# A quantised dense layer on one Trainium2 core: the products of the last third move from GpSimd to VectorE, one rounding moves to ScalarE

## The chip, the core and the metric

The program runs on one core of a Trainium2 chip. TensorE (PE) does matrix products, VectorE (DVE), ScalarE (ACT) and GpSimd (POOL) do elementwise work, SyncE (SP) issues transfers. The metric is device microseconds of one execution, as the median of several runs.

## The reference, cut to what matters

Two transformer layers over x of shape (8, 256, 128). The first has a cross attention and a dense layer whose weights and activations are quantised; the second has an mLSTM cell and four experts that are attentions. Only the dense layer is touched by the change:

```python
def act_qdq(x):                       # one scale for the whole tensor
    qmax = 2.0 ** (ACT_BITS - 1) - 1.0
    scale = jnp.maximum(jnp.max(jnp.abs(x)) / qmax, 1e-12)
    return jnp.clip(jnp.round(x / scale), -qmax - 1.0, qmax) * scale
...
def fixed_qdq_u16(x):
    scale = 1.0 / 65536.0
    return jnp.clip(jnp.round(x / scale), 0.0, 65535.0) * scale
```

In words: gate and up are two products of the quantised input with 4-bit weights, 2,048 tokens by 384 features; gate is quantised, its sigmoid is quantised to 16 bits, sigmoid times gate is the gated value, which is quantised again; quantised up times quantised gated value is quantised and goes through the down product. Every act_qdq needs the largest magnitude of the whole tensor before any value can be rounded, so the stages stand one behind the other.

## The kernel before, in words

The program is a list of blocks, each with one instruction stream for every engine and a barrier at its end: weights, cross attention, dense layer (ffn, lines 1107 to 1325), mLSTM, expert attentions. Nothing reorders the streams; an engine runs its own in the order in which it is written and waits on semaphores.

In ffn the 384 features lie as three chunks of 128 (FC = 3, LAST is the third), features across the 128 partitions and 2,048 tokens along each. The arrays up, gate and tmp are three thirds of one tile named region, so nearly every row of this stage reads region<-region, 128x2048 a chunk. Rounding is done by adding and subtracting a large constant (MAGIC), and the sigmoid is rounded by adding and subtracting SIG.

The stage around the change runs like this. VectorE takes up's peak, gets up's scale by a short exchange with TensorE (scale_vector: maximum, scale, reciprocal, lines 1097 to 1103), and then makes the gated values:

- first product: tmp = (tmp - SIG) * gate, in one instruction for chunks 0 and 1 on VectorE (L1291). For the third chunk ScalarE subtracts SIG (L1221) and GpSimd multiplies (L1236).
- peaks of the three chunks (chunk_peaks, L1256, reductions on VectorE); the third one waits for GpSimd (semaphore last_v).
- scale of the gated values, again by scale_vector.
- rounding of the gated values: three instructions on VectorE (rounded, L1262), the third chunk first.
- second product: tmp = (tmp - MAGIC) * up for chunks 0 and 1 on VectorE (L1302). For the third chunk ScalarE subtracts MAGIC (L1230) and GpSimd multiplies (L1238).
- peaks again (L1256), the third again behind GpSimd; then the scale of the products (L1306 to L1311), rounding and scaling by halves (L1262, L1266), the down product on TensorE (L1202) and the residual sum (L1322).

Beside the first product and its peaks ScalarE rounds up in two passes (L1224 and L1228, three instructions each); VectorE waits for the end of these (up_n) ahead of the second product.

Of the kernel before, what the change touches and what calls it, by code (L numbers as in the profile page):

```python
# [17 lines left out]
ALU = mybir.AluOpType  # L18
ACT = mybir.ActivationFunctionType
# [15 lines left out]
FC = F // P  # L35
# [4 lines left out]
MAGIC = 1.5 * 2.0 ** 23  # L40
# [1037 lines left out]
SCALE_STEPS = 3  # L1078
# [28 lines left out]
def ffn(nc, t):  # L1107
# [5 lines left out]
    gate, up, tmp = (t.region[:, n * FC * TOK:(n + 1) * FC * TOK] for n in range(3))  # L1113
    at = lambda x, f: x[:, f * TOK:(f + 1) * TOK]
    X_Q, GATE_Q, UP_Q, GATED_Q, O_Q = range(5)
    with ExitStack() as c:
# [3 lines left out]
        magic = sb("f_magic", [P, 1])  # L1120
        unit, top_o = sb("f_unit", [P, 1]), sb("f_top_o", [P, 1])
        shared = dict(top=sb("f_top", [1, 1]), scale=sb("f_scale", [P, 5]),
                      inv=sb("f_inv", [P, 5]))
# [49 lines left out]
        place = lambda x, f, n: x[:, f * TOK + n * CH:f * TOK + (n + 1) * CH]  # L1173
        NTL = len(tiles)
        LAST = FC - 1
        off, last_v = t.sem("f2_off"), t.sem("f2_last")
        SIG = 192.0
        with nc.Block() as block:
            @block.tensor
# [27 lines left out]
            @block.scalar  # L1207
            def _(act):
                def sigmoid(f):
                    act.wait_ge(steps["gate_n"], FC + f + 1)  # L1210
                    act.activation(at(tmp, f), at(gate, f), ACT.Sigmoid).then_inc(steps["sig"], 1)

                for i in range(2 * NTL):
                    act.wait_ge(mm_done, i + 1)
                    act.activation(place(gate if i < NTL else up, *tiles[i % NTL]), banks[i % len(banks)], ACT.Copy
                                   ).then_inc(out_done, 1)
                    if i - NTL in (6, 8, 10):
                        sigmoid((i - NTL - 6) // 2)

                act.wait_ge(steps["gated_v"], FC)  # L1220
                act.activation(at(tmp, LAST), at(tmp, LAST), ACT.Copy, bias=-SIG).then_inc(off, 1)  # L1221
                act.wait_ge(q.v_done, peak_at(1) + SCALE_STEPS)
                for f in (LAST, *range(LAST)):
                    act.activation(at(up, f), at(up, f), ACT.Identity, bias=magic[:, :], scale=inv[:, UP_Q:UP_Q + 1]  # L1224
                                   ).then_inc(steps["up_n"], 1)
                for k, f in enumerate((LAST, *range(LAST))):
                    act.wait_ge(steps["up_n"], k + 1)
                    act.activation(at(up, f), at(up, f), ACT.Copy, bias=-MAGIC).then_inc(steps["up_n"], 1)  # L1228
                act.wait_ge(steps["int_n"], 1)
                act.activation(at(tmp, LAST), at(tmp, LAST), ACT.Copy, bias=-MAGIC).then_inc(off, 1)  # L1230

            @block.gpsimd
            def _(pool):

                pool.wait_ge(off, 1)
                pool.tensor_tensor(at(tmp, LAST), at(tmp, LAST), at(gate, LAST), ALU.mult).then_inc(last_v, 1)  # L1236
                pool.wait_ge(off, 2)
                pool.tensor_tensor(at(tmp, LAST), at(up, LAST), at(tmp, LAST), ALU.mult).then_inc(last_v, 1)  # L1238

            @block.vector  # L1240
            def _(v):
                def tile_peaks(first, x):
                    for i, tile in enumerate(tiles):
                        v.wait_ge(out_done, first + i + 1)
                        v.tensor_reduce(peak[:, first + i:first + i + 1], place(x, *tile), AX_X, ALU.max,
                                        apply_absolute_value=True).then_inc(peak_done, 1)

                v.memset(magic[:, :], MAGIC)

                def chunk_peaks(x, done, n, counted, products):  # L1250
                    for f in range(FC):
                        if f == LAST:
                            v.wait_ge(last_v, products)
                        else:
                            v.wait_ge(done, n + f + 1)
                        v.tensor_reduce(peak[:, f:f + 1], at(x, f), AX_X, ALU.max, apply_absolute_value=True  # L1256
                                        ).then_inc(peak_done, 1)
                    v.wait_ge(peak_done, counted + FC)

                def rounded(x, factor, done):  # L1260

                    v.tensor_scalar(x, x, factor, MAGIC, ALU.mult, ALU.add).then_inc(done, 1)  # L1262

                def scaled(x, col, end):

                    v.tensor_scalar(x, x, MAGIC, scale[:, col:col + 1], ALU.subtract, ALU.mult).then_inc(end, 1)  # L1266

                tile_peaks(0, gate)
                v.wait_ge(peak_done, NTL)
                v.tensor_reduce(peaks[:, 0:1], peak[:, 0:NTL], AX_X, ALU.max).then_inc(q.v_done, 1)  # L1270
                scale_vector(v, t, q, GATE_Q, peak_at(0), 2 * 0)
                for f in range(FC):
                    rounded(at(gate, f), inv[:, GATE_Q:GATE_Q + 1], steps["gate_n"])
                for f in range(FC):
                    v.wait_ge(steps["gate_n"], f + 1)
                    scaled(at(gate, f), GATE_Q, steps["gate_n"])
                tile_peaks(NTL, up)
                v.wait_ge(peak_done, 2 * NTL)
                v.tensor_reduce(peaks[:, 1:2], peak[:, NTL:2 * NTL], AX_X, ALU.max).then_inc(q.v_done, 1)


                def sigmoid_to_16(part):
                    for f in ((LAST,), range(LAST))[part]:
                        v.wait_ge(steps["sig"], f + 1)
                        v.tensor_scalar(at(tmp, f), at(tmp, f), SIG, SIG + 65535.0 / 65536.0, ALU.add, ALU.min
                                        ).then_inc(steps["gated_v"], 1)

                scale_vector(v, t, q, UP_Q, peak_at(1), 2 * 1, sigmoid_to_16)
                v.wait_ge(steps["gated_v"], FC)
                for f in range(LAST):  # L1290
                    v.scalar_tensor_tensor(at(tmp, f), at(tmp, f), SIG, at(gate, f), ALU.subtract, ALU.mult  # L1291
                                           ).then_inc(steps["gated_v"], 1)
                chunk_peaks(tmp, steps["gated_v"], FC, 2 * NTL, 1)
                v.tensor_reduce(peaks[:, 2:3], peak[:, 0:FC], AX_X, ALU.max).then_inc(q.v_done, 1)  # L1294
                scale_vector(v, t, q, GATED_Q, peak_at(2), 2 * 2)

                for f in (LAST, *range(LAST)):
                    rounded(at(tmp, f), inv[:, GATED_Q:GATED_Q + 1], steps["int_n"])
                v.wait_ge(steps["up_n"], 2 * FC)
                for f in range(LAST):  # L1300
                    v.wait_ge(steps["int_n"], f + 2)
                    v.scalar_tensor_tensor(at(tmp, f), at(tmp, f), MAGIC, at(up, f), ALU.subtract, ALU.mult  # L1302
                                           ).then_inc(steps["o_v"], 1)
                chunk_peaks(tmp, steps["o_v"], 0, 2 * NTL + FC, 2)

                v.tensor_tensor(unit[:, :], scale[:, UP_Q:UP_Q + 1], scale[:, GATED_Q:GATED_Q + 1], ALU.mult).then_inc(o_scale, 1)  # L1306
                v.tensor_reduce(top_o[:, :], peak[:, 0:FC], AX_X, ALU.max).then_inc(o_scale, 1)
                v.wait_ge(o_scale, 2)
                v.tensor_tensor(peaks[:, 3:4], top_o[:, :], unit[:, :], ALU.mult).then_inc(q.v_done, 1)
                scale_vector(v, t, q, O_Q, peak_at(3), 2 * 3)  # L1310
                v.tensor_tensor(unit[:, :], unit[:, :], inv[:, O_Q:O_Q + 1], ALU.mult).then_inc(o_scale, 1)  # L1311
                v.wait_ge(o_scale, 3)
                half_chunk = lambda f, half: at(tmp, f)[:, half * TOK // 2:(half + 1) * TOK // 2]
                rounded(half_chunk(0, 0), unit[:, :], steps["o_v"])
                for k, where in enumerate(halves):
                    if k + 1 < len(halves):
                        rounded(half_chunk(*halves[k + 1]), unit[:, :], steps["o_v"])
                    v.wait_ge(steps["o_v"], LAST + k + 1)
                    scaled(half_chunk(*where), O_Q, steps["o_n"])
                for g in range(len(banks)):  # L1320
                    v.wait_ge(down_done, g + 1)
                    v.tensor_tensor(t.x[:, 4 * g:4 * g + 4, :], t.x[:, 4 * g:4 * g + 4, :],  # L1322
                                    banks[g].rearrange("p (n d) -> p n d", d=D), ALU.add).then_inc(x_done, 1)
# [564 lines left out]
```

## Time and profile before

| what | value |
|---|---|
| median of 3 runs | 944.25 us (941.45, 944.25, 945.15) |
| the profiled execution, its own time | 940.6 us |
| its span from first to last instruction | 938.8 us |
| busy share of the span: PE, DVE, ACT, POOL | 78%, 73%, 55%, 26% |
| mean granted TensorE clock | 0.86 of full |

The profiled execution is 3.65 us under the median. Times in the rows are microseconds from the first instruction. A record of an engine can overlap the next one of the same engine by some 0.08 us, so distances between starts are what adds up. The dense layer's quantised middle lies between 230 and 286 us.

### The profile page before, as it was taken

The numbers are of one execution on the slowest core, as the hardware profiler recorded it, in microseconds if no ns is written. First come the engines' busy times: TensorE is split into PE (matmuls) and PEld (weight loads), VectorE is DVE, ScalarE is ACT, GpSimd is POOL, SyncE is SP. The second block draws the span as 40 slices with busy tenths as digits, with TensorE's granted clock in tenths as the row PEclk, the third lists the DMA queues.
The fourth block names the chain that finished last, engine by engine and source line by source line (L and its number), as shares of the span: only waits on it lengthen the run. The fifth ranks groups of instructions, "written<-read, shape, count | busy, mean of one in ns | idle before, by whom it ended". The sixth has DMA issues, their size and how long they took to land.

```text
span 938.8 us, 20281 instructions
## 1 busy us (share of the span) xinstructions
PE 731.9 (78%) x7105; PEld 369.0 (39%) x7105; DVE 682.6 (73%) x1413; ACT 515.1 (55%) x647; POOL 243.3 (26%) x220
## 2 busy tenths in 40 slices
PE   3499999675046105883699999999999999999997
PEld 3234444232044004661234444444444444444443
DVE  7678885378976063886478888888888888888861
ACT  3216777426604032444217777777777677777675
POOL 3423310000324000334332332332232233233200
PEclk9658999878557556996559999999999999999998
DMA  6122210000003892000212221221212212222200
GB/s 175 40 64 68 56 54 3 1 0 0 0 1 40 95 112 35 4 3 1 64 51 59 68 63 53 71 56 52 74 52 60 66 54 59 65 61 56 71 3 6
DMA packets 82267, 44.98 MB, mean 48 GB/s; under 512 B 11432, under 2 KB 79592, under 8 KB 82218
## 3 DMA queue, kind: packets, MB, share of 16 engines
q1 hardware_dynamic: 82218, 44.33, 20.6%
q8 instruction: 30, 0.49, 0.3%
q14 instruction: 19, 0.16, 0.1%
HBM read 4.30 MB, written 1.25 MB: 6 GB/s over the span
## 4 chain that ended last, share of the span: by engine, by line
PE 36%; DVE 8%; issue 5%; ACT 2%; SPq 1%; DVEq 0%; DMA 0%; POOL 0%; ACTq 0%
PE ps_av L833 12%; PE ps_sc L802 8%; DVE row_max L936 6%; PE ps_mx L817 3%; PE ps_pj L769 3%; PE ps_pj L790 2%; PE ps_pj L781 2%; ACT attn_av L875 2%; PE ps_pj L791 2%; PE ps_pj L761 1%; DVE attn_o L956 1%; PE ps_pj L770 1%; DVE rden L954 1%; SPq L1027 1%; PE ps_pj L754 1%
## 5 line engine op out<-in xcount | busy, mean ns | idle before, releaser
L936 DVE TENSOR_REDUCE row_max<-ps_mx 128x2 f32<-128x512 f32 x640 | 407.9, 683 | 87.3 <-PE ps_mx L817 82.7
L924 ACT ACTIVATE prob<-ps_sc 128x1024 f32<-128x1024 f32 x320 | 328.1, 1025 | 150.5 <-PE ps_sc L802 148.6
L817 PE MATMUL ps_mx<-region 62*128 62x256 bf16 x1280 | 227.4, 288 | 13.4 <-DVE row_max L936 10.9
L833 PE MATMUL ps_av<-prob,v_aug 128*32 128x256 f32 x2560 | 205.8, 393 | 11.5 <-ACT attn_av L875 10.1
L802 PE MATMUL ps_sc<-region 64*128 64x256 bf16 x1280 | 205.6, 275 | 0.0
L802 PEld LDWEIGHTS ps_sc<-region 64*128 64x128 bf16 x1280 | 96.4, 94 | 138.0 <-issue 100.5
L1008 POOL TENSOR_TENSOR unit_work<-unit_work,zero_col 128x512 bf16<-128x512 f32 x40 | 41.6, 1040 | 371.4 <-ACT unit_work L905 371.4
L817 PEld LDWEIGHTS ps_mx<-region 62*128 62x128 bf16 x1280 | 87.2, 96 | 59.9 <-DVE row_max L936 44.0
L833 PEld LDWEIGHTS ps_av<-prob,v_aug 128*32 128x32 f32 x2560 | 51.4, 108 | 71.1 <-issue 49.0
L1713 DVE TENSOR_TENSOR prob<-ps_mx,region 128x384 f32<-128x384 f32 x64 | 33.8, 552 | 28.4 <-PE ps_mx L1597 20.9
L1010 POOL TENSOR_TENSOR unit_work<-unit_work 128x512 f32<-128x512 f32 x40 | 47.3, 1184 | 3.1
L1014 POOL TENSOR_TENSOR unit_work<-unit_work 128x512 bf16<-128x512 f32 x40 | 46.7, 1167 | 3.1
L886 ACT ACTIVATE v_aug<-ps_pj 128x256 f32<-128x256 f32 x40 | 15.2, 380 | 54.5 <-PE ps_pj L781 54.5
L1664 ACT ACTIVATE region<-ps_sc 128x768 f32<-128x768 f32 x32 | 25.2, 812 | 34.8 <-PE ps_sc L1588 31.1
L1012 POOL TENSOR_TENSOR unit_work<-unit_work,zero_col 128x512 bf16<-128x512 f32 x40 | 42.0, 1050 | 3.1
L769 PE MATMUL ps_pj<-wo_T,attn_oT 128*128 128x128 f32 x160 | 40.3, 335 | 1.1 <-ACT attn_oT L882 1.1
L954 DVE RECIPROCAL rden<-ps_pj 128x32 f32<-128x32 f32 x40 | 14.0, 349 | 32.1 <-PE ps_pj L754 32.1
L1584 PE MATMUL ps_sc<-v_aug 96*128 96x256 bf16 x64 | 18.5, 289 | 20.5 <-DMA v_aug<-mlstm_rows 20.0
L978 DVE SCALAR_TENSOR_TENSOR x_normed<-ps_pj,w_tok,x_normed 128x128 f32 (+1 forms) x64 | 19.5, 347 | 18.8 <-PE ps_pj L770 18.4
L1085 PE MATMUL ps_pj<-ident,f_peaks 128*1 128x128 f32 x4 | 1.4, 348 | 39.4 <-DVE f_peaks L1294 17.6
L903 ACT ACTIVATE unit_work<-ps_pj,bq_col 128x256 f32<-128x256 f32 x40 | 19.0, 475 | 21.3 <-PE ps_pj L791 19.5
L769 PEld LDWEIGHTS ps_pj<-wo_T,attn_oT 128*128 128x128 f32 x160 | 24.6, 194 | 13.0 <-ACT attn_oT L882 10.2
(257 smaller groups left out, 978.5 us busy)
## 6 DMA issues: line engine op xcount, KB each, us to landing
region<-unit_work SPq DMA_DIRECT2D x480, 64.0 KB
region<-unit_work SPq DMA_DIRECT2D x12, 512.0 KB, 13.8
region<-max_split SPq DMA_DIRECT2D x80, 8.0 KB
out<-x_normed SPq DMA_DIRECT2D x8, 128.0 KB, 1.8
region<-ctx_tok_T SPq DMA_DIRECT2D x24, 8.0 KB
prob<-in_L_ffn_wq SPq DMA_DIRECT2D x1, 256.0 KB, 3.1
prob<-in_L_ffn_wk SPq DMA_DIRECT2D x1, 256.0 KB, 3.9
wv_T<-in_L_ffn_wv SPq DMA_DIRECT2D x1, 256.0 KB, 4.2
```

The costliest lines, as they stand in the source:

```text
L769: pe.matmul(dst, t.oT[:, k * P:(k + 1) * P], t.wo[:, w, :], start=True, stop=False)
L802: mm = pe.matmul(t.ps_sc[:, s % 2, hl * S:(hl + 1) * S], t.ks[low:low + ROWS, columns(j, at + k * P, P)], t.qs[low:low + ROWS, columns(j, ...
L817: mm = pe.matmul(t.ps_mx[:, half % 2, hl * S:(hl + 1) * S], t.qs[low:low + MAX_ROW, columns(j2, at + qt * P, P)], t.ks[low:low + MAX_ROW, ...
L833: mm = pe.matmul(t.ps_av[hl * QUAD:(hl + 1) * QUAD, g // 2 * S:(g // 2 + 1) * S], v_aug, t.prob[:, s % 4, hl * S:(hl + 1) * S], start=(odd ...
L924: act.activation(t.prob[:, s % 4, :], t.ps_sc[:, s % 2, :], ACT.Exp).then_inc(prob, 1)
L936: v.tensor_reduce(t.mx[:, j % 2, o, 2 * pair:2 * pair + 2, qt], t.ps_mx[:, half % 2, :].rearrange("p (h k) -> p h k", h=2), AX_X, ALU.max) ...
L1008: pool.tensor_tensor(part(0), src, zeros, ALU.add).then_inc(split_1, 1)
L1010: pool.tensor_tensor(t.rest[:, :, :], src, part(0), ALU.subtract).then_inc(split_r, 1)
L1012: pool.tensor_tensor(part(1), t.rest[:, :, :], zeros, ALU.add).then_inc(split_2, 1)
L1014: pool.tensor_tensor(part(2), t.rest[:, :, :], part(1), ALU.subtract).then_inc(split_3, 1)
L1664: act.activation(dec[:, hp % 2, :, :], t.ps_sc[:, hp % 2, :].rearrange("p (h n) -> p h n", h=2)[:, :, 0:3 * P], ACT.Exp).then_inc(decay, 1)
L1713: v.tensor_tensor(cmat[:, h, :], t.ps_mx[:, h % 2, 0:3 * P], dec[:, h // 2 % 2, h % 2, :], ALU.mult).then_inc(prod, 1)
```

## The change

Both products of the third chunk join the loops on VectorE (three instructions where there were two), and GpSimd has no work in this block any more. ScalarE's two subtractions for that chunk (L1221, L1230) go, since VectorE's form of the product subtracts too. The rounding of the third chunk of the gated values moves from VectorE's three to one instruction on ScalarE, in the form that already rounds up (scale and bias from columns); it waits for the reciprocal of the scale, and VectorE waits for it (last_n) ahead of the third of its second products. Later semaphore counts follow.

```diff
         place = lambda x, f, n: x[:, f * TOK + n * CH:f * TOK + (n + 1) * CH]
         NTL = len(tiles)
         LAST = FC - 1
-        off, last_v = t.sem("f2_off"), t.sem("f2_last")
+        last_n = t.sem("f2_last_n")
         SIG = 192.0
         with nc.Block() as block:
             @block.tensor
@@ -1217,8 +1217,6 @@
                     if i - NTL in (6, 8, 10):
                         sigmoid((i - NTL - 6) // 2)
 
-                act.wait_ge(steps["gated_v"], FC)
-                act.activation(at(tmp, LAST), at(tmp, LAST), ACT.Copy, bias=-SIG).then_inc(off, 1)
                 act.wait_ge(q.v_done, peak_at(1) + SCALE_STEPS)
                 for f in (LAST, *range(LAST)):
                     act.activation(at(up, f), at(up, f), ACT.Identity, bias=magic[:, :], scale=inv[:, UP_Q:UP_Q + 1]
@@ -1226,16 +1224,9 @@
                 for k, f in enumerate((LAST, *range(LAST))):
                     act.wait_ge(steps["up_n"], k + 1)
                     act.activation(at(up, f), at(up, f), ACT.Copy, bias=-MAGIC).then_inc(steps["up_n"], 1)
-                act.wait_ge(steps["int_n"], 1)
-                act.activation(at(tmp, LAST), at(tmp, LAST), ACT.Copy, bias=-MAGIC).then_inc(off, 1)
-
-            @block.gpsimd
-            def _(pool):
-
-                pool.wait_ge(off, 1)
-                pool.tensor_tensor(at(tmp, LAST), at(tmp, LAST), at(gate, LAST), ALU.mult).then_inc(last_v, 1)
-                pool.wait_ge(off, 2)
-                pool.tensor_tensor(at(tmp, LAST), at(up, LAST), at(tmp, LAST), ALU.mult).then_inc(last_v, 1)
+                act.wait_ge(q.v_done, peak_at(2) + SCALE_STEPS)
+                act.activation(at(tmp, LAST), at(tmp, LAST), ACT.Identity, bias=magic[:, :],
+                               scale=inv[:, GATED_Q:GATED_Q + 1]).then_inc(last_n, 1)
 
             @block.vector
             def _(v):
@@ -1247,12 +1238,9 @@
 
                 v.memset(magic[:, :], MAGIC)
 
-                def chunk_peaks(x, done, n, counted, products):
+                def chunk_peaks(x, done, n, counted):
                     for f in range(FC):
-                        if f == LAST:
-                            v.wait_ge(last_v, products)
-                        else:
-                            v.wait_ge(done, n + f + 1)
+                        v.wait_ge(done, n + f + 1)
                         v.tensor_reduce(peak[:, f:f + 1], at(x, f), AX_X, ALU.max, apply_absolute_value=True
                                         ).then_inc(peak_done, 1)
                     v.wait_ge(peak_done, counted + FC)
@@ -1287,21 +1275,24 @@
 
                 scale_vector(v, t, q, UP_Q, peak_at(1), 2 * 1, sigmoid_to_16)
                 v.wait_ge(steps["gated_v"], FC)
-                for f in range(LAST):
+                for f in range(FC):
                     v.scalar_tensor_tensor(at(tmp, f), at(tmp, f), SIG, at(gate, f), ALU.subtract, ALU.mult
                                            ).then_inc(steps["gated_v"], 1)
-                chunk_peaks(tmp, steps["gated_v"], FC, 2 * NTL, 1)
+                chunk_peaks(tmp, steps["gated_v"], FC, 2 * NTL)
                 v.tensor_reduce(peaks[:, 2:3], peak[:, 0:FC], AX_X, ALU.max).then_inc(q.v_done, 1)
                 scale_vector(v, t, q, GATED_Q, peak_at(2), 2 * 2)
 
-                for f in (LAST, *range(LAST)):
+                for f in range(LAST):
                     rounded(at(tmp, f), inv[:, GATED_Q:GATED_Q + 1], steps["int_n"])
                 v.wait_ge(steps["up_n"], 2 * FC)
-                for f in range(LAST):
-                    v.wait_ge(steps["int_n"], f + 2)
+                for f in range(FC):
+                    if f == LAST:
+                        v.wait_ge(last_n, 1)
+                    else:
+                        v.wait_ge(steps["int_n"], f + 1)
                     v.scalar_tensor_tensor(at(tmp, f), at(tmp, f), MAGIC, at(up, f), ALU.subtract, ALU.mult
                                            ).then_inc(steps["o_v"], 1)
-                chunk_peaks(tmp, steps["o_v"], 0, 2 * NTL + FC, 2)
+                chunk_peaks(tmp, steps["o_v"], 0, 2 * NTL + FC)
 
                 v.tensor_tensor(unit[:, :], scale[:, UP_Q:UP_Q + 1], scale[:, GATED_Q:GATED_Q + 1], ALU.mult).then_inc(o_scale, 1)
                 v.tensor_reduce(top_o[:, :], peak[:, 0:FC], AX_X, ALU.max).then_inc(o_scale, 1)
@@ -1315,7 +1306,7 @@
                 for k, where in enumerate(halves):
                     if k + 1 < len(halves):
                         rounded(half_chunk(*halves[k + 1]), unit[:, :], steps["o_v"])
-                    v.wait_ge(steps["o_v"], LAST + k + 1)
+                    v.wait_ge(steps["o_v"], FC + k + 1)
                     scaled(half_chunk(*where), O_Q, steps["o_n"])
                 for g in range(len(banks)):
                     v.wait_ge(down_done, g + 1)
```

VectorE, from up's scale to the end of the second peaks, before:

```order
L1103 RECIPROCAL f_inv<-f_scale 128x1
L1291 SCALAR_TENSOR_TENSOR region<-region 128x2048 x2
L1256 TENSOR_REDUCE f_peak<-region 128x1 x3
L1294 TENSOR_REDUCE f_peaks<-f_peak 128x1
L1097 TENSOR_REDUCE f_top<-ps_pj 1x1
L1101 TENSOR_SCALAR f_scale<-ps_pj 128x1
L1103 RECIPROCAL f_inv<-f_scale 128x1
L1262 TENSOR_SCALAR region<-region,f_inv 128x2048 x3
L1302 SCALAR_TENSOR_TENSOR region<-region 128x2048 x2
L1256 TENSOR_REDUCE f_peak<-region 128x1 x3
```

VectorE, the same place, after:

```order
L1103 RECIPROCAL f_inv<-f_scale 128x1
L1279 SCALAR_TENSOR_TENSOR region<-region 128x2048 x3
L1244 TENSOR_REDUCE f_peak<-region 128x1 x3
L1282 TENSOR_REDUCE f_peaks<-f_peak 128x1
L1097 TENSOR_REDUCE f_top<-ps_pj 1x1
L1101 TENSOR_SCALAR f_scale<-ps_pj 128x1
L1103 RECIPROCAL f_inv<-f_scale 128x1
L1250 TENSOR_SCALAR region<-region,f_inv 128x2048 x2
L1293 SCALAR_TENSOR_TENSOR region<-region 128x2048 x3
L1244 TENSOR_REDUCE f_peak<-region 128x1 x3
```

Two products of 2,048 elements are added and one rounding is taken away; nothing else moves on this engine.

ScalarE, from the end of the first part of the layer to the end of its block, before:

```order
L1215 ACTIVATE region<-ps_sc 128x512
L1221 ACTIVATE region<-region 128x2048
L1224 ACTIVATE region<-region,f_magic,f_inv 128x2048 x3
L1228 ACTIVATE region<-region 128x2048 x3
L1230 ACTIVATE region<-region 128x2048
L1178 UNCONDITIONAL_BRANCH
```

ScalarE, the same place, after:

```order
L1215 ACTIVATE region<-ps_sc 128x512
L1222 ACTIVATE region<-region,f_magic,f_inv 128x2048 x3
L1226 ACTIVATE region<-region 128x2048 x3
L1228 ACTIVATE region<-region,f_magic,f_inv 128x2048
L1178 UNCONDITIONAL_BRANCH
```

The subtraction ahead of the rounding of up is gone, the one behind it is replaced by the rounding of the third chunk, and no table load is added. TensorE's and SyncE's instructions are the same as before; GpSimd's two products are gone from its stream.

## Rows read from the trace of the kernel before

**Rows 1.** Windows: length, busy us (instructions) by engine, PE clock, DMA share, GB/s.

```profile
core 0: us, PE busy (x) PEld busy (x) DVE busy (x) ACT busy (x) POOL busy (x), PEclk, DMA share, GB/s
...
230.00:250.00 20.00, 0.95 (x3) 0.58 (x3) 19.90 (x13) 13.27 (x7) 4.94 (x1) 0.50 0.00 0
250.00:267.00 17.00, 0.95 (x3) 0.57 (x3) 15.71 (x15) 1.91 (x1) 9.14 (x1) 0.50 0.00 0
```

**Rows 2.** Timeline at the first product: start, duration, engine, line, operation [idle before <-releaser].

```profile
234.36 1.91 ACT L1221 ACTIVATE region<-region 128x2048 f32<-128x2048 f32 x1 [5.35 <-DVE region L1285]
...
234.63 8.81 DVE L1291 SCALAR_TENSOR_TENSOR region<-region 128x2048 f32<-128x2048 f32 x2
236.18 6.05 ACT L1224 ACTIVATE region<-region,f_magic,f_inv 128x2048 f32<-128x2048 f32 x3
236.35 4.94 POOL L1236 TENSOR_TENSOR region<-region 128x2048 f32<-128x2048 f32 x1 [47.01 <-ACT region L1221]
242.13 5.50 ACT L1228 ACTIVATE region<-region 128x2048 f32<-128x2048 f32 x3
243.36 6.66 DVE L1256 TENSOR_REDUCE f_peak<-region 128x1 f32<-128x2048 f32 x3
```

**Rows 3.** By line: ns min/median/max, first and last start.

```profile
L1291 DVE SCALAR_TENSOR_TENSOR region<-region x2: 2291/4446/6602, 234.6 to 236.8; 128x2048 f32<-128x2048 f32 x2
...
L1302 DVE SCALAR_TENSOR_TENSOR region<-region x2: 2285/2286/2287, 255.6 to 257.8; 128x2048 f32<-128x2048 f32 x2
...
L1256 DVE TENSOR_REDUCE f_peak<-region x6: 2269/2276/2286, 243.4 to 264.5; 128x1 f32<-128x2048 f32 x6
...
L1224 ACT ACTIVATE region<-region,f_magic,f_inv x3: 2081/2082/2082, 236.2 to 240.1; 128x2048 f32<-128x2048 f32 x3
```

**Rows 4.** Timeline at the second product.

```profile
252.02 3.68 DVE L1262 TENSOR_SCALAR region<-region,f_inv 128x2048 f32<-128x2048 f32 x3
253.34 1.91 ACT L1230 ACTIVATE region<-region 128x2048 f32<-128x2048 f32 x1 [5.71 <-DVE region L1262]
255.33 9.14 POOL L1238 TENSOR_TENSOR region<-region 128x2048 f32<-128x2048 f32 x1 [14.04 <-ACT region L1230]
255.61 4.49 DVE L1302 SCALAR_TENSOR_TENSOR region<-region 128x2048 f32<-128x2048 f32 x2
260.01 6.77 DVE L1256 TENSOR_REDUCE f_peak<-region 128x1 f32<-128x2048 f32 x3
266.82 0.16 DVE L1306 TENSOR_TENSOR f_unit<-f_scale 128x1 f32<-128x1 f32 x1
```

**Rows 5.** Timeline behind the block's barrier, where GpSimd fills a tile.

```profile
286.29 3.51 POOL L1432 MEMSET v_aug<- 96x4096 f32 x1 [21.82 <-POOLq L1178]
286.31 3.90 ACT L1442 ACTIVATE prob<-ctx_tok_T 128x2048 f32<-128x2048 f32 x1 [31.05 <-PEq L1178]
...
289.06 0.77 DVE L551 TENSOR_SCALAR norm_rstd<-norm_moments 128x8 f32<-128x8 f32 x1
...
291.35 0.17 DVE L551 TENSOR_SCALAR norm_rstd<-norm_moments 128x8 f32<-128x8 f32 x1
```

**Rows 6.** Timeline: the down product and the last residual sum.

```profile
271.47 13.81 PE L1202 MATMUL ps_sc<-w_down_T,region 128*128 128x128 f32 x96 [2.85 <-DVE region L1266]
...
285.32 0.69 DVE L1322 TENSOR_TENSOR x_res<-x_res,ps_sc 128x512 f32<-128x512 f32 x1 [0.21 <-PE ps_sc L1202]
```

**Rows 7.** Windows of PE alone: length, busy us (instructions), granted clock, DMA share, GB/s.

```profile
277.00:278.00 1.00, 1.00 (x9) 0.77 0.00 0
...
294.00:295.00 1.00, 1.00 (x8) 0.73 0.00 0
```

**Rows 8.** Chain of waits in the expert attentions: start, duration, work.

```profile
469.18 1.15 PE ps_pj L781 x4
...
483.14 1.15 PE ps_pj L781 x4
...
497.16 0.64 PE ps_pj L781 x4
...
511.17 0.64 PE ps_pj L781 x4
```

## The prediction

> **What bounds the kernel now.** I read the windows first, to find which engine sets the length of the stretch that the change touches. From 230 to 250 us VectorE is busy for 19.90 of 20 us and from 250 to 267 us for 15.71 of 17; TensorE does about 1 us of work in each, ScalarE 13.27 and 1.91, GpSimd 4.94 and 9.14 [rows 1]. So VectorE is the bound here, and what the change is worth is what it adds to and takes from VectorE's own stream. That GpSimd is relieved of 14 us counts only where VectorE was held up by it. The timeline shows next whether it was.
>
> At the first product VectorE has two instructions of the same shape behind each other, from 234.63, 8.81 us together [rows 2]. The line's durations say that they are not alike: 2.29 and 6.60 us [rows 3]. The second starts at 236.8 and lasts 4.31 us longer than the first. GpSimd's product on the third chunk starts at 236.35 and lasts 4.94 us, to 241.29 [rows 2]; 241.29 and 2.29 us more is 243.58, and the peaks that follow on VectorE start at 243.36. So VectorE stood still until GpSimd was through and then did its product at the usual pace. A second place shows the same hold without these operands: behind the barrier a small VectorE instruction takes 0.77 us while GpSimd fills a tile from 286.29 to 289.80, and ends at 289.83; two microseconds later the same instruction takes 0.17 us. ScalarE's work beside it runs to 290.21, so it is not ScalarE that lets it go [rows 5].
>
> At the second product it is the other way round. VectorE's two instructions take 2.285 and 2.287 us [rows 3], though GpSimd's product starts ahead of them, at 255.33 against 255.61; GpSimd's takes 9.14 us in place of 4.94 and ends at 264.47 [rows 4]. Here GpSimd waits out the two VectorE products (4.49 us), and VectorE loses next to nothing: its three peaks take 6.77 us, where the first set took 6.66 [rows 2, 4]. That 0.11 us is the wait of the third peak for GpSimd.
>
> So the one large loss is the 4.3 us at the first product. Against it stand two more products on VectorE, at 2.2 us each, and one rounding less.
>
> **The change part by part.** I add distances between starts, since records overlap by some 0.08 us. An unhindered product advances the stream by (260.01 - 255.61) / 2 = 2.20 us, and a rounding by (255.61 - 252.02) / 3 = 1.20 us [rows 4].
>
> First product and its peaks. Before, the peaks start 243.36 - 234.63 = 8.73 us after the first product [rows 2]. After, three products go through with GpSimd idle: 3 x 2.20 = 6.60 us. That is 2.13 us less. The added third product has its operands ready, since it needs only the rounded sigmoid that VectorE itself made ahead of up's scale, and ScalarE's subtraction is no longer between them. The peaks wait for nothing before or after: GpSimd ended at 241.29, long before its chunk's turn.
>
> Second product and its peaks. Before: 3 roundings and 2 products, 260.01 - 252.02 = 7.99 us [rows 4]. After: 2 x 1.20 + 3 x 2.20 = 9.00 us, 1.01 us more. The third peak's wait of 0.11 us goes. Together 0.90 us more.
>
> The rounding on ScalarE costs nothing on the path. It starts as the reciprocal is there, at about 252.0 on the old clock, and the same form takes 2.08 us [rows 3], so it ends near 254.1; VectorE wants that chunk only after 2.40 us of roundings and 4.40 us of products, at 258.8. The cover is 4.7 us; if it were gone, each microsecond that ScalarE is late would hold the third product, its peak and all behind it. ScalarE's queue is free by then: its six instructions on up ended at 247.63 before [rows 2], and they now start at the reciprocal, at about 234.6 in place of 236.18, without the 1.91 us subtraction. So up's wait (up_n) is met some 6 us early, even though VectorE arrives there 2.13 us sooner. The two subtractions and GpSimd's products were on no other path: nothing else is queued behind them but the barrier at the block's end, which VectorE reaches last, with its residual sum at 285.32 [rows 6].
>
> What follows is unchanged work that starts earlier by 2.13 - 0.90 = **1.23 us**: one exchange for the scale, the halves, the down product of 13.81 us on TensorE, the sum. The one thing that need not move with it is TensorE's clock. During the down product the granted clock rises from 1.2 to 2.4 GHz in the window from 277 us on (mean 0.77), after 6 us of matmuls; it rises again after a fall at 294 us (mean 0.73), in the next block [rows 6, 7]. If such a rise stayed where it is while the work came 1.23 us sooner, 1.23 us more would run at half speed, a loss of 0.6 us; if it came earlier by as much beyond the work, a gain of 0.6. I take zero, and keep 1.2 us on both sides for the two rises. Behind these, the experts hardly feel the clock: one unit of theirs comes 483.14 - 469.18 = 13.96 us after the other while four matmuls take 1.15 us, and 511.17 - 497.16 = 14.01 us after it once they take 0.64 [rows 8].
>
> The sum against the profiled execution is 940.6 - 1.2 = 939.4 us. That execution is 3.65 us under the median of the three runs, and nothing in a single trace says where the others lose this, so the forecast for the median is 944.25 - 1.23 = **943.0 us**. About 0.5%, or 4.7 us, is what a measurement of this kernel can tell from no change, so this is a forecast of no difference that can be seen in the total.
>
> **The rivals.** *The second product held VectorE too, in most executions.* Which engine waits at the second product could fall out differently from run to run: GpSimd's product started 0.28 us ahead of VectorE's and yet waited [rows 4], while at the first one GpSimd started in the middle of a VectorE product and got in ahead of the next [rows 2]. Had it got in at the second as well, VectorE would have stood from 255.61 until 255.33 + 4.94 = 260.27, 4.66 us, less the 0.11 us at the third peak: 940.6 + 4.55 = 945.15 us. Two of the three runs are at 944.25 and 945.15, and the third at 941.45 is near the profiled one. The change takes GpSimd out of this stage, so every execution would come to 939.4 us, 0.51% under the median. For it speaks the gap between the runs; against it that a spread of 0.4% needs no such cause, and that the one trace shows VectorE going first twice in a row. The Trainium skill (SBUF — State Buffer, section "Who interferes with whom") says that a VectorE instruction with two SBUF inputs and a GpSimd instruction that reads SBUF exclude each other for a whole instruction, and that whoever issues first goes first. The first product agrees with the order of the records only if GpSimd's request at 236.35 counts ahead of VectorE's next instruction, and by the same reading GpSimd should have gone first at the second, where the trace has it wait; by that rule the time would be the 939.4 us of this rival.
>
> *The hold comes from ScalarE and stays.* While VectorE's slow product ran, ScalarE was also at work on the same tile, with its scaled form from 236.18 to 242.23 [rows 2]. If that form is what holds VectorE, taking GpSimd away returns nothing. Then the first stage pays the third product in full, 3 x 2.20 + 4.31 - 8.73 = 2.18 us more; the second pays 0.90; and ScalarE's new instruction of the same form stands beside VectorE's roundings and could hold these for its 2.08 us. That is 5.2 us more, **949.4 us**, 0.55% slower. It decides as soon as a VectorE product beside the scaled form takes 4 us or more. Against it: VectorE's delay ends with GpSimd's end to 0.2 us, and not with ScalarE's at 242.23, from which a product would end at 244.4; and the small instruction of rows 5 was let go by GpSimd with ScalarE still busy. The same section of the Trainium skill says that ScalarE, with ports of its own, never waits for another engine or makes one wait within SBUF; by that this rival has no chance, and I leave it a small one.
>
> *The gain is lost to the clock behind it.* That is the 1.2 us above: 944.2 us, no difference. It lies within the forecast's own range.
>
> **How the numbers follow.** The forecast, with or without the clock's share, gets 0.74. VectorE held at both products in most runs gets 0.20. ScalarE as the cause, with mishaps of the same size, gets 0.06. The forecast's own range takes the runs' distance from their median, 2.8 us below and 0.9 above, and 1.2 us of clock on either side: 943.0 - 4.0 = 939.0 to 943.0 + 2.1 = 945.1. It holds the first rival's 939.4 and leaves out the second, so it is the range for 8 in 10 as well. Faster by over 0.5% (under 939.5) is the first rival, 0.20; slower by over 0.5% (over 949.0) is the second, 0.06; the rest, 0.74, is within 0.5%.
>
> **What the changed profile would show.** If the steps are right: three first products of 2.29 us each, and the peaks start 6.6 us after the first of them in place of 8.7; two roundings and three products of together 9.0 us; ScalarE's rounding over some 4 to 5 us before the third product starts; no wait of VectorE between; and from up's reciprocal to the last residual sum 1.2 us less. The prediction is wrong if any of the first products still takes over 4 us (then GpSimd wasn't the cause), if VectorE stands ahead of the third second product (then ScalarE came late), or if the stage is 1.2 us shorter and the total falls by 4 us or more (then other executions lost more to GpSimd than the profiled one did).

## The result, and the profile of the changed kernel

Measured side by side, the changed kernel takes 937.8 us (median of 6 runs, 935.91 to 939.37), the kernel before 943.32 us (6 runs, 941.45 to 945.15): a ratio of 0.9938 with a 95% interval of 0.9924 to 0.9953, 5.5 us less. The forecast was 943.0 us with a range down to 939.0: the sign was right, the size was not.

The profiled execution of the changed kernel took 938.78 us (span 937.0), 1.8 us less than the profiled one of before. Its timeline at the first product, in the columns of [rows 2]:

```profile
235.27 6.69 DVE L1279 SCALAR_TENSOR_TENSOR region<-region 128x2048 f32<-128x2048 f32 x3
241.88 6.66 DVE L1244 TENSOR_REDUCE f_peak<-region 128x1 f32<-128x2048 f32 x3
...
235.27 6.07 ACT L1222 ACTIVATE region<-region,f_magic,f_inv 128x2048 f32<-128x2048 f32 x3 [5.62 <-DVE f_inv L1103]
```

Three products advance VectorE by 241.88 - 235.27 = 6.61 us, where two had taken 8.73 [rows 2]. ScalarE's scaled form starts at the same moment and runs beside all three. At the second product, as in [rows 4]:

```profile
250.54 2.48 DVE L1250 TENSOR_SCALAR region<-region,f_inv 128x2048 f32<-128x2048 f32 x2
252.94 6.69 DVE L1293 SCALAR_TENSOR_TENSOR region<-region 128x2048 f32<-128x2048 f32 x3
259.55 6.66 DVE L1244 TENSOR_REDUCE f_peak<-region 128x1 f32<-128x2048 f32 x3
266.25 0.16 DVE L1297 TENSOR_TENSOR f_unit<-f_scale 128x1 f32<-128x1 f32 x1
...
250.55 2.09 ACT L1228 ACTIVATE region<-region,f_magic,f_inv 128x2048 f32<-128x2048 f32 x1 [3.81 <-DVE f_inv L1103]
```

Two roundings and three products: 259.55 - 250.54 = 9.01 us. ScalarE's rounding ends at 252.64, 4.7 us before the third product starts at 257.3. The windows that answer to [rows 1]:

```profile
230.00:250.00 20.00, 1.80 (x6) 1.12 (x6) 18.87 (x17) 11.46 (x6) 0.00 (x0) 0.50 0.00 0
250.00:267.00 17.00, 0.40 (x2) 0.11 (x2) 16.37 (x13) 2.09 (x1) 0.00 (x0) 0.50 0.00 0
```

VectorE is the bound as before and GpSimd does nothing. All six products are alike by the lines' durations, as in [rows 3]:

```profile
L1279 DVE SCALAR_TENSOR_TENSOR region<-region x3: 2283/2283/2291, 235.3 to 239.7; 128x2048 f32<-128x2048 f32 x3
...
L1293 DVE SCALAR_TENSOR_TENSOR region<-region x3: 2283/2283/2283, 252.9 to 257.3; 128x2048 f32<-128x2048 f32 x3
```

So in this one pair of traces the stage went as summed. What the stage takes is best read between two reciprocals of VectorE (L1103), the one for up's scale and the one for the scale of the last products, since only the change and no matmul of size lies between. Before:

```profile
234.43 0.16 DVE L1103 RECIPROCAL f_inv<-f_scale 128x1 f32<-128x1 f32 x1
...
268.85 0.16 DVE L1103 RECIPROCAL f_inv<-f_scale 128x1 f32<-128x1 f32 x1
```

After:

```profile
235.07 0.16 DVE L1103 RECIPROCAL f_inv<-f_scale 128x1 f32<-128x1 f32 x1
...
268.27 0.16 DVE L1103 RECIPROCAL f_inv<-f_scale 128x1 f32<-128x1 f32 x1
```

From start to start 34.42 us and 33.20. That is 1.22 us less. The medians differ by 5.5. The question for the experiments is where the other 4 us are.

### The profile page after: what moved, and what is told of

It is laid out like the page before. It is cut to its first block, busy times and chain, and to the rows that moved or that the text cites. A ratio compares the mean times of both kernels' runs of the same rounds, so it can differ in the third digit from the quotient of the medians.

```text
span 937.0 us, 20279 instructions
## 1 busy us (share of the span) xinstructions
PE 732.2 (78%) x7105; PEld 369.4 (39%) x7105; DVE 681.1 (73%) x1414; ACT 513.1 (55%) x646; POOL 229.1 (24%) x218
## 4 chain that ended last, share of the span: by engine, by line
PE 36%; DVE 8%; issue 5%; ACT 2%; SPq 1%; DVEq 0%; DMA 0%; POOL 0%; ACTq 0%
PE ps_av L833 12%; PE ps_sc L802 8%; DVE row_max L936 6%; PE ps_mx L817 3%; PE ps_pj L769 3%; PE ps_pj L790 2%; PE ps_pj L781 2%; ACT attn_av L875 2%; PE ps_pj L791 2%; PE ps_pj L761 1%; DVE attn_o L956 1%; PE ps_pj L770 1%; DVE rden L954 1%; SPq L1027 1%; PE ps_pj L754 1%
## 5 line engine op out<-in xcount | busy, mean ns | idle before, releaser
L1215 ACT ACTIVATE region<-ps_sc 128x512 f32<-128x512 f32 x24 | 14.1, 598 | 28.8 <-PE ps_sc L1185 28.8
```

## The experiments

Theory 1: the profiled execution of before was not a usual one. At the second product GpSimd, which there had waited, goes first in most executions, and VectorE stands still. Theory 2: the second product is always as in that trace, and the 4 us lie behind the stage, in the clock or the transfers.

**The kernel before, profiled again.** No edit; two copies on one chip, a third on another.

> The kernel before, once more, with a new profile. Theory 1 (which engine goes first at the second product differs from execution to execution, and GpSimd wins in most): the new profile may show VectorE's first second product at some 6.9 us and the second peaks starting at 264.6 instead of 260.0, with an execution of about 945 us. Theory 2 (the second product is always as in the first profile, and the executions differ behind the stage, in the clock or the transfers): both second products at 2.29 us whatever the total. Ratio to the kernel before 1.000 in both.

> The kernel before a third time, for one more profile of the second product. Theory 1: either order may stand there, and the total goes with it by 4.6 us. Theory 2: 2.29 us each.

> The kernel before once more, for one more profile of the second product. Theory 1: VectorE held (first second product of 6.5 us) with an execution of 942 to 946 us, or not held with one of 938 to 941 us.

Measured, for the first copy: 943.95 us (942.04 to 946.57, 12 runs), ratio 1.0016 (0.9999 to 1.0033). The three profiled executions took 944.61, 942.79 and 945.76 us. The first one's timeline at the second product, its two reciprocals, and the products' line:

```profile
256.43 4.72 POOL L1238 TENSOR_TENSOR region<-region 128x2048 f32<-128x2048 f32 x1 [14.04 <-ACT region L1230]
256.72 8.78 DVE L1302 SCALAR_TENSOR_TENSOR region<-region 128x2048 f32<-128x2048 f32 x2
265.42 6.66 DVE L1256 TENSOR_REDUCE f_peak<-region 128x1 f32<-128x2048 f32 x3
```

```profile
235.52 0.16 DVE L1103 RECIPROCAL f_inv<-f_scale 128x1 f32<-128x1 f32 x1
...
274.15 0.17 DVE L1103 RECIPROCAL f_inv<-f_scale 128x1 f32<-128x1 f32 x1
```

```profile
L1302 DVE SCALAR_TENSOR_TENSOR region<-region x2: 2279/4430/6580, 256.7 to 263.2; 128x2048 f32<-128x2048 f32 x2
```

The same program, and the other order: GpSimd's product takes 4.72 us in place of the 9.14 of [rows 4], and VectorE's first product 6.58 us in place of 2.28. The peaks start 265.42 - 256.72 = 8.70 us after the first product; in [rows 4] it was 4.40. Between the two reciprocals lie 38.63, 38.63 and 38.64 us in the three, against 34.42: 4.21 us. Theory 2 falls: the stage itself differs. From here on an execution is called held when VectorE stands still for GpSimd at the second product, as in these three, and unheld when GpSimd waits there, as in [rows 4].

What lies outside the two reciprocals does not go with the order. Spans less the stage are 938.8 - 34.42 = 904.4 us in the trace of [rows 4] and 904.2, 902.4 and 905.4 in the three (spans 942.8, 941.0 and 944.0); in all thirteen profiles of this case, whatever the kernel, they lie between 902.0 and 905.4. With the 1.8 us by which a run's time exceeds its span, an estimate from these is 938.2 to 941.6 us for an unheld execution of the kernel before and 942.4 to 945.8 for a held one. So the time of a run that was not profiled mostly tells its kind, but for runs near 942.

**Each product alone.** The first experiment moves only the first product of the last third to VectorE:

```diff
-                act.wait_ge(steps["gated_v"], FC)
-                act.activation(at(tmp, LAST), at(tmp, LAST), ACT.Copy, bias=-SIG).then_inc(off, 1)
...
-                pool.tensor_tensor(at(tmp, LAST), at(tmp, LAST), at(gate, LAST), ALU.mult).then_inc(last_v, 1)
-                pool.wait_ge(off, 2)
...
-                for f in range(LAST):
+                for f in range(FC):
                     v.scalar_tensor_tensor(at(tmp, f), at(tmp, f), SIG, at(gate, f), ALU.subtract, ALU.mult
...
```

> Only the first product's third chunk goes to VectorE (ScalarE's subtraction for it goes too); the second product stays on GpSimd. By the sum of the prediction 2.13 us less: 941.2 us, ratio 0.9977. Theory 1: the same 2.1 us, since the hold at the second product stays in most executions; the profile shows there either 2.29 and 2.29 us or one of some 6.9 us. Theory 2 (a change to what lies behind the stage): no bound on the total, about 940 us if the gain hangs on the stage's shift.

Measured: 938.3 us, ratio 0.9969 (0.9951 to 0.9987), where the kernel before had a median of 942.91. (The ratios of this document are the recorded ones with their intervals; they are not quotients of the medians, which would be 0.9951 here.) The twelve runs spread over 6.7 us: eight lie between 936.4 and 938.74, four between 940.26 and 943.14. The profiled one, 936.4 us, has VectorE ahead at the second product:

```profile
252.73 9.14 POOL L1234 TENSOR_TENSOR region<-region 128x2048 f32<-128x2048 f32 x1 [63.82 <-ACTq L1178]
253.01 4.49 DVE L1298 SCALAR_TENSOR_TENSOR region<-region 128x2048 f32<-128x2048 f32 x2
257.42 6.77 DVE L1252 TENSOR_REDUCE f_peak<-region 128x1 f32<-128x2048 f32 x3
```

Between the reciprocals 32.30 us, 2.12 less than the 34.42 of the unheld kernel before: the step was priced at 2.13. The median is lower than that alone gives, as two thirds of these runs lie in the low group. That these are the unheld ones is what theory 1 says, and only one of them was profiled; but the same estimate as above, with 32.30 us for the stage, gives 936.1 to 939.5 us unheld and 940.3 to 943.7 held, and the two groups fit these within 0.1 us.

The second moves only the second product, with its rounding on ScalarE:

```diff
-                act.wait_ge(steps["int_n"], 1)
-                act.activation(at(tmp, LAST), at(tmp, LAST), ACT.Copy, bias=-MAGIC).then_inc(off, 1)
+                act.wait_ge(q.v_done, peak_at(2) + SCALE_STEPS)
+                act.activation(at(tmp, LAST), at(tmp, LAST), ACT.Identity, bias=magic[:, :],
+                               scale=inv[:, GATED_Q:GATED_Q + 1]).then_inc(off, 1)
...
-                pool.wait_ge(off, 2)
-                pool.tensor_tensor(at(tmp, LAST), at(up, LAST), at(tmp, LAST), ALU.mult).then_inc(last_v, 1)
...
-                for f in (LAST, *range(LAST)):
+                for f in range(LAST):
                     rounded(at(tmp, f), inv[:, GATED_Q:GATED_Q + 1], steps["int_n"])
...
-                for f in range(LAST):
-                    v.wait_ge(steps["int_n"], f + 2)
+                for f in range(FC):
...
```

> Only the second product's third chunk goes to VectorE and its rounding to ScalarE; the first product stays on GpSimd. By the sum of the prediction, with the second product unhindered before, 0.90 us more: 944.2 us, ratio 1.001. Theory 1, with VectorE held there in most executions: 4.55 - 0.90 = 3.6 us less, 939.7 us, ratio 0.996. Theory 2: 0.9 us more in the stage, the rest open.

Measured: 940.97 us (939.04 to 942.71), ratio 0.9993 (0.9979 to 1.0006). Neither forecast ratio lies in the interval, not the 1.001 of the prediction's sum and not the 0.996 of theory 1 with nearly every execution held. The kernel before was a mixture on that chip: ten of its 29 runs lie at 940.81 or below. With these ten as unheld, an estimate is 4.21 x 19/29 - 0.91 = 1.8 us less, ratio 0.998, at the interval's low end. So by time alone this run parts the theories poorly. The trace shows the stage:

```profile
250.40 2.48 DVE L1261 TENSOR_SCALAR region<-region,f_inv 128x2048 f32<-128x2048 f32 x2
250.40 2.10 ACT L1230 ACTIVATE region<-region,f_magic,f_inv 128x2048 f32<-128x2048 f32 x1 [4.41 <-DVE f_inv L1103]
252.79 6.69 DVE L1304 SCALAR_TENSOR_TENSOR region<-region 128x2048 f32<-128x2048 f32 x3
```

35.33 us between the reciprocals: 0.91 more than the unheld 34.42, as priced, and 3.30 less than the held 38.63. Against the median of the unchanged copy on the same chip, 943.95, whose twelve runs all lie from 942.04 up, it is 3.0 us less. So the edit that costs in one kind of execution gains in the other.

**Shifting the race.** If the order hangs on when GpSimd's request comes, moving it by tens of nanoseconds should decide it. One kernel delays GpSimd by cutting ScalarE's subtraction in two, one is meant to delay VectorE by a tiny fill:

```diff
-                act.activation(at(tmp, LAST), at(tmp, LAST), ACT.Copy, bias=-MAGIC).then_inc(off, 1)
+                for half in range(2):
+                    part = at(tmp, LAST)[:, half * TOK // 2:(half + 1) * TOK // 2]
+                    act.activation(part, part, ACT.Copy, bias=-MAGIC).then_inc(off, 1)
...
-                pool.wait_ge(off, 2)
+                pool.wait_ge(off, 3)
```

```diff
+                v.memset(pad[:, :], 0.0)
                 v.wait_ge(steps["up_n"], 2 * FC)
```

> The kernel before, with ScalarE's subtraction ahead of the second product cut into two halves, so that GpSimd's second product is asked for some 0.1 to 0.2 us later. Theory 1 (a race: GpSimd's request leads VectorE's next product by 0.28 us in a trace where VectorE goes first and by 0.29 in those where GpSimd does): VectorE now always goes first, its second products take 2.29 us each, about 939.5 us, ratio 0.996, and no execution near 944. Rival (the order is drawn by something else, and a lead of 0.1 us more or less tells nothing): both orders still occur, median about 943, ratio 1.000.

> The kernel before, with one more VectorE instruction, a fill of one column of a tile that nobody reads, between the roundings and the second products, so that VectorE's first second product comes some 0.06 to 0.09 us later behind GpSimd's request. Theory 1: GpSimd now always goes first, the first second product takes 6.5 us, about 944 us, ratio 1.001 to 1.003 against a kernel before of mixed executions, and none near 939.5. Rival: both orders still occur, ratio 1.000.

Measured: with GpSimd late 943.34 us, ratio 1.000 (0.9988 to 1.0012), one run of twelve at 939.67 and the others from 942.33 up. With the fill 943.83 us, ratio 1.000 (0.9987 to 1.0012), all from 942.11 up, and its profile has VectorE held, with 38.62 us between the reciprocals. The one low run with GpSimd late is the profiled one:

```profile
254.28 9.05 POOL L1240 TENSOR_TENSOR region<-region 128x2048 f32<-128x2048 f32 x1 [14.13 <-ACT region L1232]
254.47 4.49 DVE L1304 SCALAR_TENSOR_TENSOR region<-region 128x2048 f32<-128x2048 f32 x2
```

GpSimd's record now starts 0.19 us ahead of VectorE's product instead of 0.28 (254.47 - 254.28), and VectorE went first, but the eleven other times say that mostly it did not. A tenth of a microsecond does not decide it, so this part of theory 1 falls. The fill tells nothing, for two reasons. On this chip the kernel before itself lay in the upper group nearly always (22 of 23 runs from 942.01 up). And by the profile the fill did not move VectorE's product, whose record stands 0.29 us behind GpSimd's as without it:

```profile
257.06 4.72 POOL L1238 TENSOR_TENSOR region<-region 128x2048 f32<-128x2048 f32 x1 [14.04 <-ACT region L1230]
257.35 6.58 DVE L1303 SCALAR_TENSOR_TENSOR region<-region 128x2048 f32<-128x2048 f32 x1
257.37 0.06 DVE L1299 MEMSET f_pad<- 128x1 f32 x1
```

**GpSimd asks when VectorE is under way.** One wait more, for the end of VectorE's third rounding:

```diff
                 pool.wait_ge(off, 2)
+                pool.wait_ge(steps["int_n"], FC)
                 pool.tensor_tensor(at(tmp, LAST), at(up, LAST), at(tmp, LAST), ALU.mult).then_inc(last_v, 1)
```

> The kernel before, with GpSimd's second product also waiting for the end of VectorE's third rounding, so that it is asked for while VectorE's first second product already runs, as at the first product. Theory 1 (a request that falls into a VectorE product is served at the end of that product, as it was at the first product in every trace): second products of 2.29 and some 6.5 us in every execution, GpSimd's product of some 6.5 us in its record, about 944.5 us, a single group. Rival (whoever has started its first product keeps the port for both): 2.29 and 2.29 us, GpSimd's record some 8.8 us, about 939.5 us.

Measured: 940.6 us, all six runs from 940.18 to 941.55, ratio 0.9965 (0.9951 to 0.9978). The rival holds here:

```profile
257.06 4.48 DVE L1303 SCALAR_TENSOR_TENSOR region<-region 128x2048 f32<-128x2048 f32 x2
257.29 8.62 POOL L1239 TENSOR_TENSOR region<-region 128x2048 f32<-128x2048 f32 x1 [14.56 <-DVE region L1263]
261.46 6.77 DVE L1257 TENSOR_REDUCE f_peak<-region 128x1 f32<-128x2048 f32 x3
```

VectorE keeps both products and GpSimd waits for both, in 8.62 us by its record. Between the reciprocals lie 34.43 us, as in the unheld trace. What theory 1 said of this run, a request served at the end of the VectorE product into which it falls, did not come. Ten of the eleven runs of the kernel before beside it lie from 942.1 to 945.44. One wait on GpSimd, with all the same work, removes this upper group: the clearest sign that the hold at the second product is what most executions lost.

**Taking turns, and the changed kernel beside it.** GpSimd keeps both products but waits until VectorE's two products of that stage are done; ScalarE rounds and subtracts for the last third:

```diff
-                act.wait_ge(steps["int_n"], 1)
+                act.wait_ge(q.v_done, peak_at(2) + SCALE_STEPS)
+                act.activation(at(tmp, LAST), at(tmp, LAST), ACT.Identity, bias=magic[:, :],
+                               scale=inv[:, GATED_Q:GATED_Q + 1]).then_inc(off, 1)
+                act.wait_ge(off, 2)
                 act.activation(at(tmp, LAST), at(tmp, LAST), ACT.Copy, bias=-MAGIC).then_inc(off, 1)
...
                 pool.wait_ge(off, 1)
+                pool.wait_ge(steps["gated_v"], FC + LAST)
...
-                pool.wait_ge(off, 2)
+                pool.wait_ge(off, 3)
+                pool.wait_ge(steps["o_v"], LAST)
...
-                for f in (LAST, *range(LAST)):
+                for f in range(LAST):
...
```

> GpSimd keeps both products of the last third, but starts each one only when VectorE's two products of the same stage are done, so that the two engines never want the port at once; ScalarE also rounds that third, as in the changed kernel. Theory 1: first stage 4.40 us of products, two peaks of 2.2 us beside GpSimd's 4.7 to 4.9 us, the third peak behind GpSimd: about 11.5 us in place of 13.3 in the changed kernel; second stage 2.40 + 4.40 + 4.9 + 2.2 = 13.9 in place of 15.7. Together 3.6 us under the changed kernel, 934.2 us. Rival (GpSimd slows VectorE's peaks, or starts late by its wait): no gain over the changed kernel, 937.8 us or more.

> The changed kernel once more, beside the others on the same chip. Theory 1: 937.8 us, a single group of executions with a spread of the order of 3 us, since no order is left to chance in this stage; both kinds of product at 2.29 us. Ratio 0.994 to 0.996, by how many of the executions of the kernel before have VectorE held.

> The kernel in which GpSimd's products wait their turn, once more. Theory 1: about 934.8 us as before, ratio 0.990 to 0.991. Rival (the first median was low by chance): 937 us, ratio 0.994 like the changed kernel.

Measured: taking turns 934.84 us, ratio 0.9912 (0.9891 to 0.9932), and again 935.22 us, 0.9902 (0.9886 to 0.9918). The changed kernel beside it 937.49 us (936.45 to 938.86), ratio 0.9941 (0.9922 to 0.9959), with 33.20 us between the reciprocals as in its first profile. Taking turns has 29.60, 3.60 less, as summed; the medians lie 2.65 us apart, and on that chip its slowest run (936.34) is below the fastest of the changed kernel (936.45):

```profile
233.96 4.49 DVE L1296 SCALAR_TENSOR_TENSOR region<-region 128x2048 f32<-128x2048 f32 x2
...
238.37 4.47 DVE L1261 TENSOR_REDUCE f_peak<-region 128x1 f32<-128x2048 f32 x2
238.60 4.53 POOL L1240 TENSOR_TENSOR region<-region 128x2048 f32<-128x2048 f32 x1 [50.33 <-DVE region L1296]
...
243.16 2.29 DVE L1261 TENSOR_REDUCE f_peak<-region 128x1 f32<-128x2048 f32 x1 [0.32 <-POOL region L1240]
```

Beside the peaks GpSimd's product takes 4.53 us, less than in any of the other kernels, and the peaks take 2.2 us each as ever. The peaks' only loss is a wait of 0.32 us for GpSimd.

## Why the prediction was wrong, point by point

- **VectorE sets the length of the stage.** Right: its stream was shortened and the stage followed to a few hundredths of a microsecond.
- **The first product: 8.73 us to 6.60, 2.13 less.** Right: 6.61, and 2.12 with this edit alone. VectorE stood still for GpSimd there in every profile that kept this product on GpSimd, but for the kernel in which GpSimd waits its turn.
- **The second product: one product more and one rounding less, 0.90 more.** The sum of work was right (9.01 us against 9.00, and 0.91 with this edit alone). The step that failed is the other side of it: what VectorE loses to GpSimd at the second product, taken as the 0.11 us of the one trace. In the three further profiles of the unchanged kernel it is 38.63 - 34.42 = 4.21 us more. The prediction had this as its first rival, at 4.55 us and a chance of 0.20. The rival's mechanism was right, its size was a little high, and it was the usual case, not the exception. The prediction's own last sign of being wrong, a stage 1.2 us shorter with a total lower by 4 us or more, is what came.
- **The base.** The forecast took the small gain of the profiled execution off the median of the runs, 944.25 - 1.23, and so mixed an unheld execution's gain with a median of mostly held ones. Against a held execution the stage gains 38.63 - 33.20 = 5.43 us, and the medians differ by 5.5.
- **The range.** It ended at 939.0, a little under the rival's 939.4. The result, 937.8, is lower. That 939.4 was summed from an execution with 904.4 us outside the two reciprocals; the result leaves 937.8 - 1.8 - 33.20 = 902.8 us there, within the 902.0 to 905.4 of the thirteen profiles, so no further gain of the change is needed to account for it. Why that part varies stays open.
- **The clock behind the stage, taken as zero with 1.2 us on either side.** In the one pair of profiles the down product took 13.29 us in place of the 13.81 of [rows 6], as the clock rose 4.9 us behind its start in place of 6.0 (worked out from the mean clock of the window in which it rises). That is not shown to come from the change: the product takes 13.47 to 13.52 us in the three further profiles of the kernel before and 12.74 in the second one of the changed kernel.
- **ScalarE's rounding is hidden, and ScalarE does not hold VectorE.** Right: 4.7 us of cover, and every product at 2.28 or 2.29 us beside the scaled form. The second rival is out. The trace agrees here with the Trainium skill (SBUF — State Buffer, section "Who interferes with whom"), by which ScalarE's ports are its own.
- **The rule on who goes first.** The Trainium skill (SBUF — State Buffer, section "Who interferes with whom") gives the port pair that VectorE and GpSimd share to whoever issues first. That the two exclude each other agrees with every trace here in which both have a product to do: held, VectorE's product takes 6.58 us beside GpSimd's 4.72; unheld, GpSimd's record has 9.14 us beside VectorE's two products, 4.49. The order is not told by the records' starts: GpSimd's record leads by 0.28 or 0.29 us in all four profiles of the unchanged kernel, and it waits in one and goes first in three.

Here is the row that answers to [rows 6] in the changed kernel, and two windows of PE, where the clock is at its full level from 276 us on, in [rows 7] only after the window that starts at 277:

```profile
270.89 13.29 PE L1202 MATMUL ps_sc<-w_down_T,region 128*128 128x128 f32 x96 [2.85 <-DVE region L1254]
```

```profile
275.00:276.00 1.00, 1.00 (x8) 0.61 0.00 0
276.00:277.00 1.00, 1.00 (x12) 1.00 0.00 0
```

What stays open is what decides the order. At the first product GpSimd asks in the middle of a VectorE product and gets in behind it; at the second, asked for just after VectorE's product has begun, it waits for two. Why the one and not the other, and why the unchanged kernel falls on both sides from run to run, no run here settles. Nor do the runs say why the shares differ: on one chip, in the same series, the kernel before has ten of 29 runs at 940.81 us or below and its unedited copy none of twelve.

## What to carry to other kernels

Where VectorE and GpSimd want two-operand work on SBUF tensors at the same time, what one profile shows of their order is one throw: profile the same program several times before pricing it, above all when the profiled time lies away from the median. Work on GpSimd is cheap here not beside VectorE's products but beside its reductions; a wait that makes them take turns gave 3.6 us in the stage over giving GpSimd's work to VectorE. A gain has to be taken off a time of the same kind of execution.

## What the runs showed of the hardware that was not expected

Executions of one unchanged program differed by 4.21 us in one stage, by the order in which two engines got through at a single place. GpSimd's product of 2,048 elements took 4.53 us beside VectorE's reductions and 8.62 to 9.14 us by its record when it waited, so its record holds its wait. And in one profile a product of GpSimd whose record starts 0.23 us behind the start of a VectorE product waited for the next VectorE product as well.
